# The last slots in an order of their own, by halves of the tokens, and the feed-forward weights rounded by three engines

**Profile.** How to read it: one execution, slowest core, us unless ns; L and a number is a source line. 1 busy time by engine, 2 the same in 40 slices (tenths; PEclk the granted TensorE clock), 3 DMA queues, 4 the chain that set the end, 5 groups by cost and what they waited for, 6 DMA issues and landing times.

```text
span 2289.0 us, 69881 instructions
## 1 busy us (share of the span) xinstructions
PE 2206.5 (96%) x23521; PEld 1901.3 (83%) x23552; DVE 1980.2 (87%) x10284; ACT 1674.2 (73%) x5174; POOL 1741.4 (76%) x2640
## 2 busy tenths in 40 slices
PE   7989999999999999999999999999999999999994
PEld 6778888888888888888888888888888888888873
DVE  6998888889888889888889888889888889888882
ACT  5766777777777777777777777777777777777772
POOL 3666778787778787778787778787778877778865
PEclk9999999999999999999999999999999999999996
DMA  4322223223223223222223223223222223222222
GB/s 155 121 84 75 94 86 101 85 94 103 94 86 101 85 94 103 94 89 98 85 93 103 94 90 98 87 91 103 93 95 93 91 88 103 93 94 94 81 79 74
DMA packets 80916, 215.13 MB, mean 94 GB/s; under 512 B 7088, under 2 KB 13872, under 8 KB 80560
## 3 DMA queue, kind: packets, MB, share of 16 engines
q10 hardware_dynamic: 35712, 130.04, 17.4%
q1 hardware_dynamic: 44848, 80.62, 10.6%
HBM read 189.66 MB, written 20.97 MB: 92 GB/s over the span
## 4 chain that ended last, share of the span: by engine, by line
PE 83%; ACT 6%; DVE 5%; POOL 3%; issue 2%; ACTq 0%; DMA 0%; another core or an unknown queue 0%; POOLq 0%; SPq 0%; DVEq 0%
PE ps_g L381 32%; PE ps_g L406 15%; PE ps_y L518 13%; PE ps_s L457 6%; PE ps_x L497 6%; PE ps_t L471 4%; PE ps_g L414 3%; ACT prob L655 2%; PE ps_g L536 2%; PE ps_x L478 2%; DVE rest L843 2%; DVE top L835 2%; ACT ffn_in L606 1%; ACT v_half L606 1%; ACT prob_t L665 1%
## 5 line engine op out<-in xcount | busy, mean ns | idle before, releaser
L973 POOL TENSOR_SCALAR prob<-prob,row_inv 128x256 f32<-128x256 f32 (+7 forms) x1024 | 433.4, 443 | 472.5 <-DVE row_inv L819 472.5
L835 DVE MAX8 top<-rest 128x8 f32<-128x256 f32 (+6 forms) x2688 | 689.9, 312 | 0.0
L843 DVE MATCH_REPLACE8 rest<-top,rest 128x256 f32<-128x256 f32 (+6 forms) x1792 | 535.4, 310 | 0.0
L655 ACT ACTIVATE prob<-prob,max_bias 128x256 f32<-128x256 f32 (+7 forms) x1024 | 414.3, 414 | 81.8 <-POOL prob L1018 81.7
L1018 POOL TENSOR_TENSOR prob<-scores,prob 128x288 f32<-128x288 f32 (+2 forms) x512 | 432.2, 866 | 2.1 <-ACT prob L644 1.9
L518 PE MATMUL ps_y<-w_out,head_hi 128*128 128x512 f32 x1024 | 389.9, 422 | 10.7 <-POOL head_lo L1007 4.8
L644 ACT ACTIVATE prob<-scores,thr_bias 128x256 f32<-128x256 f32 (+7 forms) x1024 | 347.4, 433 | 25.4 <-DVE thr_bias L849 25.4
L835 DVE MAX8 top<-scores 128x8 f32<-128x256 f32 (+7 forms) x1024 | 241.4, 298 | 133.7 <-ACT scores L632 133.6
L381 PE MATMUL ps_g<-xt_hi,wq_hi 128*128 128x256 f32 x1024 | 313.5, 306 | 0.0
L381 PE MATMUL ps_g<-ct_hi,wk_hi 128*128 128x256 f32 x1024 | 290.5, 284 | 3.0 <-DVE wk_lo L879 3.0
L381 PE MATMUL ps_g<-ct_hi,wk_lo 128*128 128x256 f32 x1024 | 290.6, 284 | 0.0
(11 more groups left out here) (116 smaller groups left out, 5660.8 us busy)
## 6 DMA issues: line engine op xcount, KB each, us to landing
w_out<-w_out_kept ACTq DMA_DIRECT2D x248, 512.0 KB, 3.4
x_in<-in_x SPq DMA_DIRECT2D x32, 512.0 KB, 3.8
res<-in_x SPq DMA_DIRECT2D x32, 512.0 KB, 3.7
out<-res SPq DMA_DIRECT2D x32, 512.0 KB, 2.8
x_in<-in_ctx SPq DMA_DIRECT2D x31, 512.0 KB, 4.0
w_out_kept<-w_out SPq DMA_DIRECT2D x8, 512.0 KB, 3.3
ffn_in<-in_L_xattn_W_proj SPq DMA_DIRECT2D x8, 256.0 KB, 4.0
res<-in_L_xattn_Wq SPq DMA_DIRECT2D x3, 512.0 KB, 5.7
```

What stands on the lines that cost most here:

```text
L655: nc.scalar.activation(at, at, ACT.Exp, bias=max_bias[:, b, n:n + 1], scale=SCALE, accum_out=row_sum[:, b, n:n + 1]).then_inc(exp_done, 1)
L835: found[j] = step(nc.vector.max(top[:, b, n, 8 * r:8 * r + 8], found_in(r, j)))
L843: found[j] = step(nc.vector.match_replace(rest[:, R_AT[j]:R_AT[j] + WIDTH[j]], top[:, b, n, 8 * r:8 * r + 8], found_in(r, j), REMOVED))
L973: return nc.gpsimd.tensor_scalar(out_, in_, a, b, ALU.mult, ALU.mult)
```

**Old kernel.**

| | before |
|---|---|
| median of 3 runs | 2291.1 us (2290.53 to 2292.04) |
| the profiled execution, its time | 2291.13 us |
| its span | 2289.0 us |
| TensorE busy | 2206.5 us, 96% |
| VectorE busy | 1980.2 us, 87% |
| GpSimd busy | 1741.4 us, 76% |
| ScalarE busy | 1674.2 us, 73% |
| TensorE busy, 2240 to 2260 us | 12.03 of 20 us |
| TensorE busy, 2260 to 2289 us | 8.70 of 29 us, mean granted clock 0.57 |
| TensorE busy, 120 to 180 us | 47.69 of 60 us |

**Reference program.**

```python
def xattn(index, memory, Wq, Wk, Wv, W_proj, b_proj):
    q, k, v = index @ Wq, memory @ Wk, memory @ Wv          # 16 heads of 64
    scores = where(causal, q @ k.T / 8, -inf)
    thresh = top_k(scores, 25)[..., -1:]
    att = softmax(where(scores >= thresh, scores, -inf))
    return (att @ v).reshape(b, t, 1024) @ W_proj + b_proj

def ffn(x, kernel, s_in, s_k, bias):
    x_q = (x.astype(bf16) / s_in).astype(float8_e4m3fn)
    k_q = (kernel / s_k).astype(float8_e4m3fn)
    return (x_q @ k_q * (s_in * s_k)).astype(bf16) + bias

x = x + tanh(g_xattn) * xattn(layernorm(x), ctx, ...)
x = x + tanh(g_ffn) * ffn(layernorm(x), ...)
```

**Modification.** The weights' rounding is spread over slots 0 to 7 of iteration 1 and slot 0 of iteration 2: ScalarE scales a quarter in the even slots, VectorE makes its step in the odd ones, GpSimd adds in the odd and subtracts in the even ones. TensorE no longer waits for it ahead of iteration 2, but in `ffn` of iteration 2. The bodies of the last two iterations are replaced on every engine by a sequence written out: the last unit's rows are scaled on VectorE, batch 30 is rounded there too, and the last batch goes by halves of 128 tokens from the output projection to the store. Declarations of the new semaphores are left out.

```diff
...
+        kern_quot = dense[:].rearrange("p t e -> p (t e)").bitcast(F32)
+        kern_step = [quot[:, 0, :], w_out_raw[:, 1, :]]
...
-            iterations(sp, body, BATCH + 2)
-            sp.wait_ge(stored, 16 * BATCH)
+            iterations(sp, body, BATCH + 1)
+            for t in range(TT):
+                sp.wait_ge(out_done, TT * (BATCH - 1) + t + 1)
+                sp.dma_start(rows(out, BATCH - 1)[:, t, :], res[:, 1, t, :]).then_inc(stored, 16)
+            sp.wait_ge(stored, 16 * (BATCH + 1))
...
             def ffn(it, t):
                 bank = general(it, ("fm", t))
+                if it == 2 and t == 0:
+                    pe.wait_ge(kern_rounded, EC)
...
-            iterations(pe, body, BATCH + 2, lambda: pe.wait_ge(scales_done, 3))
+            iterations(pe, body, BATCH)
+            first_bank[0] = g_first(BATCH, 0)
+            project_out(BATCH, 0, 5)
+            times_v(BATCH, 0, 4)
+            turn_prob(BATCH, 0, 2)
+            project_out(BATCH, 1, 5)
+            project_out(BATCH, 2, 5)
+            turn_ffn(BATCH)
+            turn_prob(BATCH, 1, 2)
+            times_v(BATCH, 2, 4)
+            ffn(BATCH, 0)
+            pe.wait_ge(head_split, UNITS // 2)
+            for b in range(2):
+                pe.wait_ge(w_out_loaded[b], 16 * (UNITS // 2 - PAIRS // 2))
+            for t in range(TT):
+                tokens = slice(t * P, (t + 1) * P)
+                for b in range(2):
+                    for n, (head, part) in enumerate(((head_hi, 0), (head_lo, 0), (head_hi, 1))):
+                        last = nc.tensor.matmul(ps_y[t][:], head[:, b, tokens], w_out[:, b, part, :],
+                                                start=False, stop=(b == 1 and n == 2))
+                last.then_inc(last_proj, 1)
+            ffn(BATCH, 1)
+            pe.wait_ge(g_free, g_before(BATCH + 1))
+            pe.wait_ge(scores_copied, 2 * UNITS)
+            turned_bank = ps_g[0][:].bitcast(BF16)
+            for t, bank in enumerate((ps_g[1], ps_s[0])):
+                pe.wait_ge(last_rounded, t + 1)
+                for c in range(EC):
+                    last = nc.tensor.transpose(turned_bank[:, (t * EC + c) * P:(t * EC + c + 1) * P],
+                                               rounded[:, t, c * P:(c + 1) * P], ident16[:])
+                last.then_inc(last_turned, 1)
+                pe.wait_ge(last_copied, t + 1)
+                for c in range(EC):
+                    last = nc.tensor.matmul(bank[:], rounded_t[:, t, c, :], w_ffn[:, c, :],
+                                            start=(c == 0), stop=(c == EC - 1))
+                last.then_inc(last_ffn, 1)
...
+            def scale_kernel(c):
+                if c == 0:
+                    act.wait_ge(kern_loaded, 16)
+                else:
+                    act.wait_ge(kern_rounded, c)
+                kern16 = grid[:].bitcast(BF16).rearrange("p t e -> p (t e)")
+                nc.scalar.activation(kern_quot, kern16[:, c * E:(c + 1) * E], ACT.Copy,
+                                     scale=scale_inv[:, 1:2]).then_inc(kern_scaled, 1)
...
+                    if it == 1 and p % 2 == 0:
+                        scale_kernel(p // 2)
+            iterations(act, body, BATCH)
+            first_bank[0] = g_first(BATCH, 0)
+            next_w_out(BATCH, 0, 4)
+            penalties(BATCH, 0, 1)
+            copy_heads(BATCH, 0, 4)
+            next_w_out(BATCH, 1, 4)
+            copy_turned(BATCH, 0, 2)
+            exponentials(BATCH, 0, 1)
+            next_w_out(BATCH, 2, 4)
+            empty(BATCH, ("ft",), copy_to(ffn_in[:, 1]), dt=BF16)
+            copy_turned(BATCH, 1, 2)
+            next_w_out(BATCH, 3, 4)
+            copy_heads(BATCH, 2, 4)
+            empty_ffn(BATCH, 0)
+            empty_ffn(BATCH, 1)
+            turned_bank = ps_g[0][:].bitcast(BF16)
+            for t, bank in enumerate((ps_g[1], ps_s[0])):
+                half = slice(t * EC * P, (t + 1) * EC * P)
+                act.wait_ge(last_turned, t + 1)
+                nc.scalar.copy(rounded_t[:, t].rearrange("p c k -> p (c k)"), turned_bank[:, half]).then_inc(last_copied, 1)
+                act.wait_ge(last_ffn, t + 1)
+                act.wait_ge(out_done, TT * (BATCH - 1))
+                nc.scalar.activation(dense[:, t, :], bank[:], ACT.Copy, scale=scale_prod[:, 0:1]).then_inc(last_dense, 1)
...
-            def round_kernel(c):
-
-                if c == 0:
-                    dve.wait_ge(kern_loaded, 16)
-                q, g = quot[:, 0, :], quot[:, 1, :]
-                kern16 = grid[:].bitcast(BF16).rearrange("p t e -> p (t e)")
-                n = step(nc.vector.tensor_scalar(q, kern16[:, c * E:(c + 1) * E], scale_inv[:, 1:2], None, ALU.mult))
-                dve.wait_ge(vec_steps, n)
-                n = step(to_grid(g, q))
-                dve.wait_ge(vec_steps, n)
-                n = step(nc.vector.tensor_tensor(q, q, g, ALU.add))
-                dve.wait_ge(vec_steps, n)
-                n = step(nc.vector.tensor_tensor(w_ffn[:, c, :], q, g, ALU.subtract))
-                dve.wait_ge(vec_steps, n)
+            def kernel_grid(c):
+                dve.wait_ge(kern_scaled, c + 1)
+                if c == 2:
+                    dve.wait_ge(w_out_split, PAIRS)
+                to_grid(kern_step[c // 2], kern_quot).then_inc(kern_grid, 1)
...
+                    if it == 1 and p % 2 == 1:
+                        kernel_grid(p // 2)
...
-                    if static(it) and it == 1 and p < EC:
-                        round_kernel(p)
-                if static(it) and it == 1:
-                    dve.sem_inc(scales_done, 1)
...
-            iterations(dve, body, BATCH + 2)
+            def round_last(t, done):
+                q, g = quot[:, t, :], grid[:, t, :]
+                n = step(to_grid(g, q))
+                dve.wait_ge(vec_steps, n)
+                n = step(nc.vector.tensor_tensor(q, q, g, ALU.add))
+                dve.wait_ge(vec_steps, n)
+                nc.vector.tensor_tensor(rounded[:, t, :], q, g, ALU.subtract).then_inc(done, 1)
+            def x2_last(t):
+                dve.wait_ge(last_proj, t + 1)
+                dve.wait_ge(res_ready, TT * (BATCH - 1) + t + 1)
+                at = res[:, 1, t, :]
+                n = step(nc.vector.scalar_tensor_tensor(out=at, in0=ps_y[t][:], scalar=gate_t[:, 0:1], in1=at,
+                                                        op0=ALU.mult, op1=ALU.add))
+                dve.wait_ge(vec_steps, n)
+                n = step(nc.vector.bn_stats(bn[:, 1, t, :], at))
+                dve.wait_ge(vec_steps, n)
+                nc.vector.bn_aggr(mean_var[:, 1, t, :], bn[:, 1, t, :]).then_inc(last_stats, 1)
+            def add_dense(batch, t):
+                at = res[:, batch % 2, t, :]
+                nc.vector.scalar_tensor_tensor(out=at, in0=dense[:, t, :], scalar=gate_t[:, 1:2], in1=at,
+                                               op0=ALU.mult, op1=ALU.add).then_inc(out_done, 1)
+            iterations(dve, body, BATCH)
+            for t in range(TT):
+                dve.wait_ge(quot_done, TT * (BATCH - 2) + t + 1)
+                dve.wait_ge(g_full, g_before(BATCH))
+                round_last(t, rounded_done)
+            inverse(BATCH, 0, 1)
+            dve.wait_ge(inv_done, UNITS)
+            for n, j in enumerate(TILES[1]):
+                at = prob[:, 1, P_AT[j]:P_AT[j] + WIDTH[j]]
+                last = nc.vector.tensor_scalar(at, at, row_inv[:, 1, n:n + 1], None, ALU.mult)
+            last.then_inc(prob_done, 1)
+            dve.wait_ge(head_copied, UNITS // 2)
+            nc.vector.tensor_tensor(head_lo[:].rearrange("p n t -> p (n t)"), head_raw[:],
+                                    head_hi[:].rearrange("p n t -> p (n t)").bitcast(F32),
+                                    ALU.subtract).then_inc(head_split, 1)
+            x2_last(0)
+            x2_last(1)
+            dve.wait_ge(last_factors, 1)
+            n = step(nc.vector.tensor_scalar(normed[:, 0, :], res[:, 1, 0, :], mean_neg[:, 1, 0:1], rstd[:, 1, 0:1],
+                                             ALU.add, ALU.mult))
+            dve.wait_ge(vec_steps, n)
+            n = step(nc.vector.tensor_scalar(quot[:, 0, :], normed[:, 0, :], scale_inv[:, 0:1], None, ALU.mult))
+            dve.wait_ge(vec_steps, n)
+            dve.wait_ge(g_full, g_before(BATCH + 1))
+            round_last(0, last_rounded)
+            dve.wait_ge(last_quot, 1)
+            round_last(1, last_rounded)
+            for t in range(TT):
+                dve.wait_ge(dense_done, TT * (BATCH - 2) + t + 1)
+                add_dense(BATCH - 2, t)
+            for t in range(TT):
+                dve.wait_ge(last_dense, t + 1)
+                n = step(nc.vector.tensor_tensor(dense[:, t, :], dense[:, t, :], bias_rows[:], ALU.add))
+                dve.wait_ge(vec_steps, n)
+                add_dense(BATCH - 1, t)
...
+            def add_kernel_grid(c):
+                pool.wait_ge(kern_grid, c + 1)
```

(41 more changed lines are left out.)

**Outcome.** Change in run time: -1.1%.

| | before | after |
|---|---|---|
| median of 3 runs | 2291.1 us | 2266.76 us (2266.56 to 2266.94) |
| ratio, 95% interval | | 0.9893 (0.9871 to 0.9916) |
| span of the profiled execution | 2289.0 us | 2264.5 us |
| start to the last unit's thresholds | 2236.95 us | 2223.80 us |
| from there to the end | 52.05 us | 40.70 us |

The account below looks back on a forecast made before the run. TensorE was taken as busy nearly throughout, with VectorE alone bounding batch 1 and one chain of waits the end. From 2291.1 us, 7.5 won at the start and 13.5 at the end gave 2270 us, range 2262 to 2278.

Parts of the forecast that it names:

- What is won early reaches the end: Whole kernel: TensorE is busy nearly all the time, so early gains should last unless another engine gives them back.
- The start, 7.5 us forecast: Batch 1, where VectorE alone holds the chain from 98 to 151 us: 8.0 + 3.0 - 3.5 = 7.5 us won.
- 8.0 us of operations off VectorE: Batch 1, four slots: scaling, add and subtract of the weights' rounding, 2.0 us each slot, leave VectorE.
- 3.0 us of TensorE's wait: Start: TensorE's wait for the end of VectorE's second batch goes, 3.0 us won.
- 3.5 us given back by GpSimd's new work: Start: GpSimd gets about ten us of adds and subtracts, some where TensorE already waits for probabilities; 3.5 us lost.
- The end, 13.5 us forecast: Last projection to last addition: batch 30 rounded before on VectorE, last batch by halves; ending near 2271.5, not 2285.1.
- the last store: Kernel's end: the half-sized last store may give a little more, not counted in the sum.
- The first half's update: Last batch: first half projected 2.5 us earlier.
- the statistics of both halves: Last batch: update and statistics of both halves done by 2260.3 us.
- GpSimd's passes at 1.38 us: End of the kernel before: one chain rounds both halves on GpSimd at 1.38 us a pass.
- Rounding the first half on VectorE: Last batch: normalising, quotient and rounding of one half priced at 3.5 us, of the other at 2.5.
- The way to slower: Batch 1: fixed orders lock slots together, GpSimd's ten us and as much waiting on the chain; about 2298 us, chance 0.02.

Follow-up runs that it names:

- The start alone: Kernel before plus weights rounded by three engines and TensorE's wait moved into the linear layer, last slots as before: 2278.04 us beside 2291.28 us.
- the wait alone: Kernel before with only TensorE's wait for VectorE's second batch moved into the linear layer, VectorE still rounding the weights: 2286.71 us beside 2291.28 us.
- the spread rounding with the wait kept: Kernel before with three engines rounding the weights, TensorE still waiting ahead of the third iteration, last slots as before: 2285.38 us beside 2291.28 us.

**Why the predicted time was close, with two terms that missed.**

The prediction was 2270 us (2262 to 2278) and the kernel took 2266.8 us. The main cause of the 24.3 us is two gains that add up. The first is 13.2 us from the weights' rounding being spread and TensorE's wait being moved, shown by a kernel with that part alone (2278.04 us beside 2291.28 us); 11.6 of them lie in batch 1 and at the border to batch 2. The second is the new last slots: 11.3 us between that kernel and the whole change (2266.76 us), and 11.35 us behind the last unit's thresholds in the traces (52.05 us before, 40.70 us after). The forecast had 7.5 and 13.5 us for them. One is 5.7 us too low and the other 2.2 us too high, and that the two errors partly cancel in the total is luck.

**What is won early reaches the end: right.** The prediction said that TensorE, busy nearly throughout, would carry an early gain to the end. The start alone gave 13.2 us on the whole kernel.

**The start, 7.5 us forecast, 13.2 measured: the wait was mis-sized.** The sum was 8.0 us of operations off VectorE, 3.0 us of TensorE's wait, less 3.5 us given back by GpSimd's new work. The times of VectorE's thresholds give 8.6, 5.6 and 2.6 us for these three, 11.6 us in all.

- The wait of TensorE for VectorE's second batch was priced by its length, 3.0 us. The stretch that holds it is 5.6 us shorter without it (13.5 us before, 7.9 with the start alone). Moving it alone took 4.6 us off the kernel. TensorE also works slower after such a pause: from 175.6 to 178.3 us its granted clock was 0.50 with the wait, and with the wait moved it was 1.00 from 170 to 180 us. With the rounding spread, the wait would have cost more, 6.5 us in the traces and 7.3 us in the medians, since VectorE is then the later of the two by more (4.3 us of wait) and TensorE's granted clock behind it is 0.51 for 5.0 us. So the two halves of the start helped each other (4.7 us for the wait alone, 5.1 us for the spread rounding with the wait kept, 11.6 us for both), and the prediction had summed them as if they were apart.
- The give-back was 2.6 us and not 3.5. It falls on the last three units of batch 1, behind the four roundings, which took VectorE 24.7 us before and 27.3 us with the rounding spread. TensorE there waits for GpSimd's probabilities for 4.4 us at a stretch, and 2.9 us before; one of GpSimd's new additions of weights, 1.3 us, stands ahead of them. That this wait is the whole of the 2.6 us is argued from the trace and not shown by a run.
- The operations off VectorE gave 8.6 us for 8.0.
- 1.6 us of the 13.2 are outside these stretches and in no term of the sum: about half a microsecond each ahead of the first rounding, in the 2000 us between and behind the last thresholds, in code that was not changed. The 2000 us alone took up to 2.4 us more in one kernel's execution than in another's, and no run shows a cause.

**The end, 13.5 us forecast, 11.35 measured: the mechanism right, three sizes off, one item left out of the sum.** Counted from the last threshold, the prediction put the last addition 34.6 us later (2271.5 - 2236.95); it came 37.5 us later (2261.34 - 2223.80). The 3.0 us, and what the last store gives against them, lie as follows.

- The first half's update came 0.9 us earlier than before and not 2.5 (21.1 us behind the last threshold where it was 22.0), and the statistics of both halves were done 1.1 us later than priced. VectorE's rounding of batch 30 can account for this: it runs beside GpSimd's work for the last unit and slows it. With that rounding back on GpSimd the update came 19.7 us behind the last threshold, and the whole stretch was 1.4 us shorter. TensorE's clock has a part in the comparison too: with the start alone and the last slots of before, the update came at 20.2 us, and the last 12 products ahead of it took 3.1 us at a granted clock of 1.00. Before they took 4.4 us, and the mean granted clock from 2250 to 2259 us was 0.77. Beside that kernel the new order has no earlier update at all.
- The prediction read GpSimd's passes at 1.38 us, which is the longest of the four; the others took 1.32, 1.26 and 1.26. The sum does not rest on it. Rounding the first half on VectorE took 4.2 us, from 2248.2 to 2252.4, and not 3.5; the second half 3.2 and not 2.5. VectorE's addition took 1.14 us beside GpSimd's work on the other half and 0.69 us when GpSimd was idle, in the second half.
- The rest is 0.5 us in the emptying. ScalarE could not empty the first product before VectorE had added batch 30 out of the same buffer: it started at 2257.02 us, released by that addition, when the product had been there since 2255.7. Behind it ScalarE copied the second half, which had been turned at 2256.26 us, from 2257.60 us on, 1.3 us late. The prediction had left batch 30's additions out of the chain. The trace shows this wait, and no kernel without it was run, so what it is worth in time is open.
- Against these, the last store, half the size, gave 0.7 us (3.2 us from the last addition to the end, 3.9 before), which the prediction had named without counting it.

**That order, engines and halves shorten the end: right, and no single one of them is most of it.** With the update, the turning and the copying of the last batch not by halves, the stretch behind the last threshold was 42.8 us and not 40.7, 2.1 us more. With GpSimd in place of VectorE for the last batch's four passes it was 43.4 us, 2.7 us more. What is left, some 6.6 us if the parts add up, goes to the smaller store (its 0.7 us are not in the 2.1), to the order and to the other operations that moved to VectorE. The traces speak for the order. Before, the last batch's first half had its quotient at 2265.03 us, and VectorE started to round it at 2270.81 us, behind the two additions of batch 30: 5.8 us of waiting. After, it started as soon as the quotient was there. No run shows that share by itself. The rows, before and after:

```profile
2264.34 0.69 POOL L973 TENSOR_SCALAR quot<-normed,scale_inv 128x512 f32<-128x512 bf16 x1
...
2270.14 0.75 DVE L948 SCALAR_TENSOR_TENSOR res<-dense,gate_t,res 128x512 f32<-128x512 bf16 x1 [1.04 <-POOL dense L1096]
...
2270.81 0.42 DVE L867 TENSOR_SCALAR grid<-quot 128x512 int32<-128x512 int32 x1
```

```profile
2248.70 0.49 DVE L1073 TENSOR_SCALAR quot<-normed,scale_inv 128x512 f32<-128x512 bf16 x1
...
2249.22 0.44 DVE L951 TENSOR_SCALAR grid<-quot 128x512 int32<-128x512 int32 x1
```

**The way to slower did not occur.** It needed the engines to lock up in batch 1. VectorE waited 2.1 us in all for ScalarE's scaling, and GpSimd's waits for VectorE's inverses, 39.4 us from 95 to 200 us before and 27.0 us after, had room for the new passes. The 2.6 us given back are what came of it.

**What to carry to other kernels.**

- A wait of TensorE can cost more than its length: 3.0 us of it cost 4.6 here. Add what its clock loses from where it works again, by the granted clock of those windows and not of the wait itself. Ask too whether a relief elsewhere makes the wait longer; two edits at one border are priced together.
- At the end of a pipelined kernel, look first for an older batch's leftovers on the last one's chain (5.8 us of waiting here), then at engines (2.7 us) and at splitting the last piece (2.1 us, and 0.7 by the smaller store).
- Before work is moved to an idle engine, look at what its neighbour does at that time. Moving batch 30's passes to VectorE took none of the time off and cost 1.4 us: three operations of GpSimd on the way to the last projection became 1.2 us longer beside them.

**What the runs showed of the hardware.**

VectorE and GpSimd slow each other. A mask of 128x512 on VectorE took 0.44 us while GpSimd worked on single columns, and 1.37 us beside a GpSimd addition of 128x512; it ended 0.3 us after that addition. The other way round, four row scalings of GpSimd took 2.34 us before and 3.30 us beside VectorE's rounding of batch 30. The timeline of the kernel after:

```profile
2249.22 0.44 DVE L951 TENSOR_SCALAR grid<-quot 128x512 int32<-128x512 int32 x1
...
2251.82 1.58 POOL L1228 TENSOR_TENSOR dense<-dense,bias_rows 128x512 bf16<-128x512 bf16 x1
...
2252.31 1.37 DVE L951 TENSOR_SCALAR grid<-quot 128x512 int32<-128x512 int32 x1
```

The Trainium skill says so in SBUF — State Buffer, section "SBUF: two separate sides": the pair of ports that the two share is an exclusive lock, which one of them holds for its whole instruction while the other waits; on VectorE's side this is for operations in a mode with two ports or with two inputs in SBUF. The mask that ends with the addition agrees. The prediction had taken every duration from rows where the neighbour happened to be idle or busy, without asking which.
